# Transformer layer on eight cores: output stored in four row blocks from two queues, and head 0's projections ordered by split terms

### What does this kernel compute?

```python
def reference(x, W_K, W_Q, W_V, W_O, w1, w2, w3):     # x 4x1024x256; 16 heads of 128; f32
    n = layernorm(x)
    k = einsum('ihd,bpd->biph', W_K, n)                # q and v in the same way
    scores = einsum('biph,biqh->biqp', k, q)
    masked = scores * mask - 1e10 * (1 - mask)         # causal
    attn = softmax(masked / sqrt(128), axis=-1)
    z = einsum('biqp,biph->biqh', attn, v)
    x = x + einsum('df,bqf->bqd', W_O, z_flat)
    n = layernorm(x)
    hidden = sigmoid(n @ quantize(w1).T) * (n @ quantize(w2).T)     # 704 wide
    return x + hidden @ quantize(w3).T                 # quantize: to -1, 0, 1
```

### What does the change do?

Three things. (1) The projections of head 0 are made term by term, and each term waits only for the parts that it reads; two steps of `QK` and `L` change places on TensorE, three filler matmuls are left out, and ScalarE's and VectorE's lists follow (`NA 3` ahead of `V 0 0`, for one). (2) The two row blocks of `DN 1` are added up in two banks, and each is added to `stream` as soon as it is done. (3) The output goes out in four stores of 128 rows, the last one issued by ScalarE.

```diff
 PE_BEFORE = [
-    ("FILL", 0, 2), ("L", 0, 0), ("L", 1, 0), ("FILL", 1, 3), ("V", 0, 0), ("V", 0, 1), ("L", 2, 0), ("QK", 0, 0), ("L", 3, 0),
-    ("V", 0, 2), ("QK", 0, 1), ("QK", 0, 2), ("S", 0, 0), ...
+    ("FILL", 0, 2), ("L", 0, 0), ("L", 1, 0), ("V", 0, 0), ("V", 0, 1), ("QK", 0, 0), ("L", 2, 0), ("L", 3, 0), ("V", 0, 2),
+    ("QK", 0, 1), ("QK", 0, 2), ("S", 0, 0), ...
 ACT_BEFORE = [
-    ("W", 0, 0), ("L", 0, 0), ("W", 0, 1), ("L", 1, 0), ("V", 0, 0), ("L", 2, 0), ("V", 0, 1), ("L", 3, 0), ("QK", 0, 0),
+    ("W", 0, 0), ("L", 0, 0), ("W", 0, 1), ("L", 1, 0), ("V", 0, 0), ("V", 0, 1), ("L", 2, 0), ("L", 3, 0), ("QK", 0, 0),
 DVE_BEFORE = [
     ("N", 0, 0), ("N", 1, 0), ("NA", 0, 0), ("NA", 1, 0), ("L", 0, 0), ("N", 2, 0), ("L", 1, 0), ("N", 3, 0), ("NA", 2, 0),
-    ("V", 0, 0), ("NA", 3, 0), ("L", 2, 0), ("V", 0, 1), ("L", 3, 0), ...
+    ("NA", 3, 0), ("V", 0, 0), ("L", 2, 0), ("V", 0, 1), ("L", 3, 0), ...
...
-        def down_bank(u):
-            return pj_ring[(len(PJ) + u) % PJ_RING]
+        def down_place(u, r):
+            return pj_ring[(len(PJ) + u + r * u) % PJ_RING][:, r * D:(r + 1) * D]
...
+        def store(eng, r):
+            eng.wait_ge(down_added, r + 1)
+            eng.dma_start(out_blocks[:, r, :], stream[:, r, :]).then_inc(out_done, 16)
...
-            for u in range(HALVES):
-                sp.wait_ge(down_added, u + 1)
-                sp.dma_start(out_blocks[:, LB * u:LB * (u + 1), :], stream[:, LB * u:LB * (u + 1), :]).then_inc(out_done, 16)
-            sp.wait_ge(out_done, 16 * HALVES)
+            for r in range(QT - 1):
+                store(sp, r)
+            sp.wait_ge(out_done, 16 * QT)
...
+            store(act, QT - 1)                       # ScalarE, after its last step
...
                 elif kind == "OUT":
-                    dve.wait_ge(down_done, h + 1)
-                    dst = stream[:, LB * h:LB * (h + 1), :].rearrange("p a b -> p (a b)")
-                    ve.tensor_tensor(dst, down_bank(h)[:, :], dst, ALU.add).then_inc(down_added, 1)
+                    for r in range(LB):
+                        dve.wait_ge(down_done, 1 if h == 0 else 2 + r)
+                        dst = stream[:, LB * h + r, :]
+                        ve.tensor_tensor(dst, down_place(h, r), dst, ALU.add).then_inc(down_added, 1)
...
+            def product_by_terms(dsts, pairs, terms):
+                for n, (a_part, b_part, waits) in enumerate(terms):
+                    for s, count in waits:
+                        pe.wait_ge(s, count)
+                    for d, (dst, todo) in enumerate(zip(dsts, pairs)):
+                        for t, (a, b) in enumerate(todo):
+                            last = te.matmul(dst, a(a_part), b(b_part), start=(n, d, t) == (0, 0, 0),
+                                             stop=n == len(terms) - 1 and t == DT - 1, skip_group_check=True)
+                return last
...
                 elif kind == "QK":
-                    if h == 0 and i < 2:
-                        pe.wait_ge(ln_lo, XN // 2 if i == 0 else XN)
...
+                    if h == 0:
+                        n = W_AT["qk_0", 0] + 1
+                        terms = {0: [("hi", "hi", [(w_hi, n), (ln_hi, XN // 2)]), ("hi", "lo", [(ln_lo, XN // 2)]),
+                                     ("lo", "hi", [(w_split, n)])],
+                                 1: [("hi", "hi", [(ln_hi, XN)]), ("lo", "hi", []), ("hi", "lo", [(ln_lo, XN)])],
+                                 2: [("hi", "hi", []), ("hi", "lo", []), ("lo", "hi", [])]}[i]
+                        product_by_terms([pj_bank(kind, h, i)[:, :]], [pairs], terms).then_inc(pj_done, 1)
+                        continue
...
                 elif kind == "V":
...
                     if h == 0:
-                        pe.wait_ge(ln_lo, i + 1)
+                        n = W_AT["v", 0] + 1
+                        terms = [("hi", "hi", [(w_hi, n), (ln_hi, i + 1)]), ("lo", "hi", [(ln_lo, i + 1)]), ("hi", "lo", [(w_split, n)])]
+                        product_by_terms(dsts, pairs, terms if i == 0 else [terms[0], terms[2], terms[1]]).then_inc(pj_done, 1)
+                        continue
...
                 elif kind == "DN":
...
                     for r in range(LB):
                         for m in HL:
-                            last = te.matmul(down_bank(h)[:, r * D:(r + 1) * D], hidden(m, h, i)[:, r * P:(r + 1) * P],
-                                             w_down[rows(i), i, :], start=i == 0 and r == 0 and m == "hi",
+                            last = te.matmul(down_place(h, r), hidden(m, h, i)[:, r * P:(r + 1) * P],
+                                             w_down[rows(i), i, :], start=i == 0 and (r == 0 or h > 0) and m == "hi",
                                              stop=i == FT - 1 and m == "lo", skip_group_check=True)
-                    if i == FT - 1:
-                        last.then_inc(down_done, 1)
+                        if i == FT - 1 and (h > 0 or r == LB - 1):
+                            last.then_inc(down_done, 1)
```

More of the change, by code:

```diff
@@ L818, in _ @@
                 elif kind == "QK":
-                    if h == 0 and i < 2:
-                        pe.wait_ge(ln_lo, XN // 2 if i == 0 else XN)
+                    pairs = [(lambda n, t=t: w_qk[h % HG, n][:, 0 if i == 1 else 1, t, :], lambda n, t=t: qk_rows(n, t, i))
+                             for t in range(DT)]
                     pj_free(pe, kind, h, i)
+                    if h == 0:
[6 more added lines that the diff above has]
+                        continue
                     if i == 0:
                         pe.wait_ge(w_split, W_AT[f"qk_{h % HG}", h // HG] + 1)
-                    product(pj_bank(kind, h, i)[:, :], [(lambda n, t=t: w_qk[h % HG, n][:, 0 if i == 1 else 1, t, :],
-                                                         lambda n, t=t: qk_rows(n, t, i)) for t in range(DT)]).then_inc(pj_done, 1)
+                    product(pj_bank(kind, h, i)[:, :], pairs).then_inc(pj_done, 1)
                 elif kind == "V":
+                    pj_free(pe, kind, h, i)
+                    dsts = [pj_bank(kind, h, i)[:, b * GW:(b + 1) * GW] for b in range(2)]
+                    pairs = [[(lambda n, t=t, kb=kb: xT[n][:, t, kb * P:(kb + 1) * P], lambda n, t=t: w_v[h % 2, n][:, t, :])
+                              for t in range(DT)] for kb in (2 * i, 2 * i + 1)]
                     if h == 0:
-                        pe.wait_ge(ln_lo, i + 1)
-                    pj_free(pe, kind, h, i)
+                        n = W_AT["v", 0] + 1
+                        terms = [("hi", "hi", [(w_hi, n), (ln_hi, i + 1)]), ("lo", "hi", [(ln_lo, i + 1)]), ("hi", "lo", [(w_split, n)])]
+                        product_by_terms(dsts, pairs, terms if i == 0 else [terms[0], terms[2], terms[1]]).then_inc(pj_done, 1)
+                        continue
                     if i == 0:
@@ L834, in _ @@
                     for b in range(2):
[L835 to L838, removed]
+                        last = product(dsts[b], pairs[b])
                     last.then_inc(pj_done, 1)
@@ L944, in _ @@
                     if i == 0:
-                        wait(pe, pj_out, len(PJ) + h - PJ_RING + 1)
+                        wait(pe, pj_out, len(PJ) + 2 * h - PJ_RING + 1)
                     pe.wait_ge(hid_lo, ff_at(h, i) + 1)
```

### What did one profiled run look like?

The page is one execution under the profiler, slowest core; times in us unless marked ns, Lnnn a source line. Parts: engine busy times, 40 slices in busy tenths (PEclk is TensorE's granted clock), DMA queues, the critical chain, the costliest instruction groups (busy, mean ns, idle before and its releaser), DMA issues.

```text
span 289.7 us, 5275 instructions; the slowest of 8 cores (289.3 to 289.7 us)
## 1 busy us (share of the span) xinstructions
PE 281.3 (97%) x1776; PEld 254.6 (88%) x1776; DVE 217.4 (75%) x445; ACT 186.0 (64%) x363; POOL 186.2 (64%) x155
## 2 busy tenths in 40 slices
PE   7899999999999999999999999999999999999995
PEld 7788888888988898998989898999898999899994
DVE  5868788786876878686878687777878686576873
ACT  1457597959595666766766757576665756584552
POOL 3603858583829698796969696979789726471200
PEclk9999999999999999999999999999999999999999
DMA  7861656777754344557545355665252514300002
GB/s 158 227 169 37 175 117 152 161 204 199 178 141 115 97 118 123 125 124 189 152 115 132 80 129 138 171 163 131 67 135 65 132 45 97 87 2 1 0 2 72
DMA packets 19658, 34.23 MB, mean 118 GB/s; under 512 B 4592, under 2 KB 6640, under 8 KB 19632
## 3 DMA queue, kind: packets, MB, share of 16 engines
q1 hardware_dynamic: 19248, 32.92, 45.5%
q0 software_dynamic: 384, 0.98, 1.4%
HBM read 13.70 MB, written 0.52 MB: 49 GB/s over the span
## 4 chain that ended last, share of the span: by engine, by line
PE 87%; DVE 4%; ACT 3%; issue 2%; POOL 2%; DMA 1%; SPq 0%; POOLq 0%; ACTq 0%; DVEq 0%
PE pj L794 42%; PE scores L794 18%; PE z_bank L908 16%; PE scores L940 4%; PE pj L950 2%; PE scores L876 1%; DMA arena<-xk 1%; PE z_bank L893 1%; DVE scores L728 1%; DVE probs L737 1%; PE pj L861 1%; ACT probsT_hi L636 1%; PE scores L813 1%; ACT k_hi L603 1%; POOL probsT_lo L543 1%
## 5 line engine op out<-in xcount | busy, mean ns | idle before, releaser
L543 POOL TENSOR_TENSOR probsT_lo<-arena,probsT_hi 128x1024 fp32r<-128x1024 f32 (+3 forms) x60 | 92.2, 1569 | 54.4 <-ACT probsT_hi L636 54.4
L625 ACT ACTIVATE probs<-scores,neg_max 128x256 f32<-128x256 f32 (+3 forms) x60 | 47.7, 795 | 29.2 <-DVE neg_max L728 29.0
L728 DVE CUSTOM_DVE_ANT_0 scores<-scores,hidden_keys 128x256 f32<-128x256 f32 (+1 forms) x64 | 52.6, 825 | 14.6 <-PE scores L794 14.5
L737 DVE STREAM_TRANSPOSE probs<-probs 128x256 f32<-128x256 f32 (+3 forms) x60 | 50.6, 843 | 12.5 <-ACT probs L625 12.4
L636 ACT ACTIVATE probsT_hi<-arena 128x1024 fp32r<-128x1024 f32 (+3 forms) x60 | 42.4, 735 | 0.0
L611 ACT ACTIVATE v_hi<-pj 128x512 fp32r<-128x512 f32 x32 | 19.1, 598 | 31.0 <-PE pj L794 31.0
L794 PE MATMUL pj<-xT_hi,w_qk_hi 128*128 128x512 f32 x96 | 38.1, 396 | 0.1
L794 PE MATMUL pj<-xT_lo,w_qk_hi 128*128 128x512 f32 x96 | 37.7, 393 | 0.0
L794 PE MATMUL pj<-xT_hi,w_qk_lo 128*128 128x512 f32 x96 | 37.4, 390 | 0.0
L794 PE MATMUL pj<-w_v_hi,xT_hi 128*128 128x256 f32 x128 | 36.5, 286 | 0.9 <-POOL w_v_lo L507 0.3
L794 PE MATMUL pj<-w_v_hi,xT_lo 128*128 128x256 f32 x128 | 36.2, 283 | 0.0
(11 more groups left out here) (112 smaller groups left out, 695.5 us busy)
## 6 DMA issues: line engine op xcount, KB each, us to landing
arena<-probs SPq DMA_DIRECT2D x228, 80.0 KB, 2.1
raw_qkv<-wqkv SPq DMA_DIRECT2D x24, 256.0 KB, 3.9
raw_ff<-w SPq DMA_DIRECT2D x3, 704.0 KB, 7.6
raw_o<-wo SPq DMA_DIRECT2D x8, 256.0 KB, 4.3
raw_ff<-w SPq DMA_DIRECT2D x2, 640.0 KB, 6.5
arena<-xk SPq DMA_DIRECT2D x4, 256.0 KB, 5.0
arena<-probs POOLq DMA_DIRECT2D x12, 80.0 KB, 2.9
stream<-xq SPq DMA_DIRECT2D x1, 512.0 KB, 6.7
```

The source lines that it names most:

```text
L543: gp.tensor_tensor(turned_probs("lo", r), cells_of(turned[h % 2], r), turned_probs("hi", r).bitcast(f32), ALU.subtract).then_inc(pl_done, 1)
L625: sc.activation(cells_of(probs[h % 2][:, :], i), by_cell(src), ACT.Exp, bias=neg_max[:, h, i:i + 1], scale=-1.0, accum_out=row).then_inc(s ...
L728: ve.tensor_tensor_reduce(out=tile, in0=tile, in1=hidden_keys[:, S - keys_of(i):], scale=1.0, scalar=LARGEST, op0=ALU.add, op1=ALU.min, ac ...
L737: ve.transpose(own, own).then_inc(tr_done, 1)
```

### How long did it take before?

| what | us |
|---|---|
| time, median of 3 runs (lowest, highest) | 291.5 (291.28, 291.61) |
| the profiled execution's own time | 291.48 |
| its span, slowest core (cores 289.3 to 289.7) | 289.7 |
| TensorE busy | 281.3 (97%) |
| VectorE busy | 217.4 (75%) |
| ScalarE busy | 186.0 (64%) |
| GpSimd busy | 186.2 (64%) |

### Faster or slower?

About level: a run takes 0.42% less time than it did.

The changed kernel took 290.3 us (median of 10 runs; lowest 290.17), the kernel before 291.47 in the same rounds: a ratio of 0.9958, with a 95% interval of 0.9948 to 0.9968. The profiled span fell from 289.7 to 288.4 us.

The account below looks back on a forecast made before the run. The prediction took TensorE, busy for 97% of the span, to bound the kernel. From 291.5 us it took off 0.7 at the start and 0.5 at the end, giving 290.3 us, range 289.7 to 291.0.

Parts of the forecast that it names:

- The start brings 0.7 us: Kernel start: TensorE's stream moves up 1.0 us, part is lost at VectorE, first score matmul moves from 20.42 to near 19.7.
- VectorE's row of lo parts: Kernel start: v_lo is made near 14.5 us, then lo parts of 0.69 each come back to back until q_lo.
- a bank freed late: Kernel start, in the opposing case: VectorE frees the ring's banks later than TensorE needs them, so the start gains nothing.
- The third term hides most of the late lo parts: Head 0's projections at the start: the third term hides most of the delay from VectorE's later lo parts.
- The heads carry all or nearly all of it: Heads between start and end: TensorE hardly idles there, so all or nearly all of the start's 0.7 us is kept.
- The end brings 0.5 us: Kernel end: last add ends about 0.1 us earlier and the half-size last store saves 0.4 more, together -0.5.
- The last store is worth 0.4 us: Kernel end: 128 KB put at about 2.4 us, between 2.1 for 80 KB moves and 2.8 before: -0.4.
- ScalarE's queue spares a wait behind SyncE's issue: Last store at the end: ScalarE is idle by then, and its queue avoids waiting behind SyncE's issue; no separate size given.
- The strongest way to the other side: Both ends: start gains nothing and shifts head 0's softmax, fourth store and ScalarE's queue add fixed cost: 291.9 us.
- a second fixed cost: Adds at the end: two adds carry two fixed costs; first starts some 0.2 us earlier, last ends about 0.1 earlier.

### Why was the prediction right, and which of its steps were off?

**The main cause.** The change cut 1.17 us (291.47 to 290.3), and by the medians the two ends of the kernel share it about evenly. With the change of the start alone the kernel took 290.72 us, with that of the end alone 290.71, beside 291.28 for the kernel before: 0.56 and 0.57 us, with intervals of 0.2 to 0.7 and 0.3 to 0.8. At the start, the hi-hi matmuls run before the lo parts (the rests of the rounded values) are there: with all waits put ahead of each product, the rest of the change in place, the kernel took 291.51 us and no gain was left. At the end, the last store is half as large and lands in 1.8 us rather than 2.2 to 2.5: with the last 256 rows in one store again, the kernel took 290.67 us, against 290.28 with stores of 128 rows in the same rounds. The predicted 290.3 us was the measured time. That it fits to the tenth is partly luck: by the medians the start brought some 0.1 us less than its term and the end some 0.1 more.

**"The start brings 0.7 us": over-sized.** The forecast let TensorE's first V matmul come 1.0 us sooner, right behind the transposes, and took back 0.3 for VectorE's row of lo parts. The first V matmul did move from 10.31 to 9.26 us, but the first score matmul only by 0.51 (20.42 to 19.91). VectorE made the first v_lo at 14.66, near the forecast 14.5; but its lo parts did not run back to back until q_lo: VectorE stood idle 0.69 us for the q product's hi part. The step that failed is where the loss was put. On the slowest core it is the norm of the last rows, in front of the lo parts, that hardly moved. This norm needs the reciprocal deviation, which GpSimd makes after two weight splits, and VectorE starts it at 13.87 us, at 13.92 before. What needs it could only catch up with that time: its transposes went from 15.34 to 14.80, where TensorE idles 0.42 us for it, and the first v_lo, put behind the norm, ends at 15.35 and lets the third V start at 15.41, only 0.29 sooner than before. Of this loss 0.22 us came back, since the following q projection takes its hi-hi term at 16.95, before xT_lo is done at 17.14. Putting v_lo ahead of the norm again left the time at 290.19 us: transposes and freed bank are equally late. That part of the forecast, a bank freed late, was thus a true wait in the trace and no cause by itself.

**What the forecast left out: TensorE's warm-up and the other cores.** The norm is late on the slowest core because the whole chain is. In the changed kernel the last norm starts 6.02 to 6.41 us behind the first transposes on all eight cores, and the first score matmul 12.06 to 12.43 behind them. On the slowest core these transposes start at 7.83, directly behind 5.49 us of warm-up and the filler matmuls, though VectorE had their rows ready at 6.85. Meanwhile VectorE stands idle 1.21 us for the hi part of these rows, since its fixed list has the statistics of the last rows behind them. On core 6 the same warm-up matmuls took 4.56 us, the transposes start at 7.06 and the first score matmul at 19.16, which is 1.0 us sooner than on any core before the change (20.19). There the full microsecond was kept. In the kernel before, the two cores with a warm-up of 5.49 us have the earliest first score matmul, 20.19 both, as the first V waits for w_v_lo anyway. On one core of the changed kernel a late load did what the warm-up does elsewhere: TensorE waited 0.5 us for the norm of the first rows. All this is read from the traces of single executions; a shorter warm-up was not run, so what it would bring is not shown.

That the norm clips the start behind the first V is read from traces too. With the statistics and the deviation earlier in the lists, the norm came 4.01 and 4.04 us behind the first V on two cores (4.55 at least without that), and the first score matmul some 0.2 us sooner behind it. On the slowest core of that run the norm stayed late and the time was 290.31 us.

**"The third term hides most of the late lo parts": right, and worth more than said.** The forecast was that TensorE, with the term that needs the late part put last in a product, works on while that part is made. With all waits put ahead of each product instead, TensorE waited 0.97 us for w_v_lo at the first V and 1.07 for xT_lo at the third, and the first score matmul came at 21.09 us. The new order of the steps without the terms' own waits is a loss of 0.67 us against the old order's 20.42; these waits turn it into a gain.

**"The heads carry all or nearly all of it": right.** The forecast was that what the start gains isn't lost in the sixteen heads. From the first score matmul to the start of the last matmul it is 265.43 us before and 265.42 after, 265.41 with the start alone.

**"The end brings 0.5 us": right, or under-sized by about 0.1.** With two adds of 256 columns in banks of their own, the first starts 0.08 us behind the start of the last matmul, while TensorE still works on the other row block; the single add of 512 columns started 0.32 behind it. The two took 0.76 us together, the one 0.69. Store issue came 0.16 us closer to the last matmul, not 0.1. The last store is worth 0.4 us, as forecast, but not by the forecast's reading: that set 2.8 us, from issue to the end of the span, beside the 2.1 us in which moves of 80 KB land. Like with like, the landing went from 2.4 or 2.5 us to 1.8, and issue to end from 2.68 to 2.25 by the medians of eight cores; that 128 KB would land below those 2.1 us was not foreseen. By the slowest cores of the two profiled executions the end brings 0.78 us, by the medians of their eight cores 3.71 - 3.12 = 0.59, and by the run with the end alone 0.57. The slowest core of one execution misleads here: for the same store it shows 2.62 us from issue to end with the start alone and 2.82 before.

**"ScalarE's queue spares a wait behind SyncE's issue": wrong.** With all four stores on SyncE the kernel took 290.28 us, the last one again issued right behind its add and landed in 1.8 us: SyncE's issue of the store before it, 0.33 us, fits into the second add. The Trainium skill, page "DMA: Bandwidth & Descriptors", section "Issuing engines are not separate DMA queues", says that transfers from any engine run on the same 16 DMA engines, and that starting them from several saves only the issuing time. By that rule the queue is worth nothing where the issue is hidden, and the run agrees, with 290.28 beside 290.3.

The same page, section "Anatomy of one DMA — SWDGE (gpsimd) path", has a transfer cost a fixed 2.0 us or so plus its bytes at 436 GB/s; an estimate from that page for 128 KB less is 0.3 us. These stores are not issued by GpSimd, and here the measurement decides: 0.39 us by the times, and 1.8 us for the whole landing of 128 KB.

**The strongest way to the other side**, no gain at the start and a dearer end, 291.9 us, did not happen. Its first half nearly did: without the terms' waits the same lists lose at the start.

### What carries over to other kernels?

When a first matmul is allowed to start earlier, look for the next input that hasn't moved, here the last norm at 13.9 us: the gain of its transposes is clipped to the time that TensorE was behind that input (15.34 against 14.80 us). Look also at what TensorE does ahead of its first matmul, here a warm-up that cost nothing while a later wait covered it and that the changed kernel's start runs into, and at all cores, as the slowest one sets the time. A product of several terms can wait term by term, which can be worth more than the order of steps around it. At the end of a kernel, cut the last store to what the last operation makes and add up in separate banks; another queue for it helps only if the issue isn't hidden already.

### What did the hardware show beyond that?

- Splitting one add of 128x512 into two of 128x256 cost only 0.07 us more (0.76 against 0.69), less than I had put down for a second fixed cost.
- The 24 warm-up matmul records (12 matmuls) took 4.81 us on the slowest core of the kernel before and 5.49 on that of the changed kernel, at the same instructions and a granted clock of 1.00; on another core of the changed kernel they took 4.56. On the cores with 5.49 us no record is shorter than 421 ns, on those with 4.56 the last ones last 275 ns; the granted clock in the records does not differ, and why the cores differ stays open. In the changed kernel the warm-up ends between 6.26 and 7.20 us. Across its eight cores the first V matmul starts between 8.57 and 9.26 us.
